# Edge keys of a graph layer handled once for two groups of edges

## The diff under test

One fetch of 64 key rows serves two groups. The pointers, the turn on TensorE and the conversion on VectorE are done for 64 windows at once, in the even group (turn: in the last quarter of the odd group). The key tiles lose their slots.

```diff
-            def fetch_keys(s, g):
-                pool.wait_ge(keys_pointed, g + 1)
+            def fetch_keys(i):
+                pool.wait_ge(keys_pointed, i + 1)
...
-                pool.indirect_dma_start(out=raw_keys[0:WG, s, :, :].rearrange("p e k -> p (e k)"), out_offset=None,
+                pool.indirect_dma_start(out=raw_keys[0:LW, :, :].rearrange("p e k -> p (e k)"), out_offset=None,
...
-                    pool.wait_ge(keys_turned, g + 1)
-                    pool.sem_inc(taken, 1)
-                    fetch_keys(1 - s, g + 1)
+                    if s == 0:
+                        pool.wait_ge(keys_turned, i + 1)
+                        pool.sem_inc(taken, 1)
+                        fetch_keys(i + 1)
...
-            nc.vector.tensor_copy(key_idx[:, :], window_row[:, 0:SLOTS]).then_inc(keys_pointed, SLOTS)
+            nc.vector.tensor_copy(key_idx[:, :], window_row[:, 0:1]).then_inc(keys_pointed, 1)
...
-                    dve.wait_ge(keys_turned, g + 2)
-                    dve.wait_ge(mix_read, g * Q + 1)
-                    nc.vector.tensor_copy(key_idx[:, s:s + 1], window_row[:, bass.ds(g + 2, 1)]).then_inc(keys_pointed, 1)
+                    if s == 0:
+                        dve.wait_ge(keys_turned, i + 1)
+                        dve.wait_ge(mix_read, g * Q + 1)
+                        nc.vector.tensor_copy(key_idx[:, :], window_row[:, bass.ds(i + 1, 1)]).then_inc(keys_pointed, 1)
...
-                        if q == Q - 1:
-                            pe.wait_ge(keys_in[1 - s], (i + (1 + s)) * 16)
-                            turn_keys(1 - s)
+                        if q == Q - 1 and s == SLOTS - 1:
+                            pe.wait_ge(keys_in, (i + 2) * 16)
+                            turn_keys()
```

More of the change, by code:

```diff
@@ L667, in prepare_sorted @@
         start, last = sb("node_start", [P, J]), sb("node_last", [P, J])
-        part, first_of = sb("last_part", [P, J]), sb("first_of_window", [P, WG])
+        part, first_of = sb("last_part", [P, J]), sb("first_of_window", [P, SLOTS, SLOTS * WG])
         drop = sb("drop_any", [P, T])
@@ L679, in _ @@
                                     pattern=[[1, P]], channel_multiplier=-1).then_inc(tri, 1)
-            nc.gpsimd.memset(first_of[:, :], 0.0).then_inc(tri, 1)
+            nc.gpsimd.memset(first_of[:, :, :], 0.0).then_inc(tri, 1)
             nc.gpsimd.memset(window_row[:, :], 0).then_inc(tri, 1)
             pool.wait_ge(tri, 5)
-            nc.gpsimd.affine_select(out=first_of[:, :], in_=first_of[:, :], compare_op=ALU.not_equal, fill=2.0, base=0,
-                                    pattern=[[-WD, WG]], channel_multiplier=1).then_inc(tri, 1)
+            for k in range(SLOTS):
+                nc.gpsimd.affine_select(out=first_of[:, k, :], in_=first_of[:, k, :], compare_op=ALU.not_equal, fill=2.0, base=k * P,
+                                        pattern=[[-WD, SLOTS * WG]], channel_multiplier=1).then_inc(tri, 1)
         @block.sync
@@ L755, in _ @@
             dve.wait_ge(summed, 2)
-            step(nc.vector.tensor_copy(window_row[:, 0:J], b.banks[0:WG, 2, 0:J]))
+            step(nc.vector.tensor_copy(window_row[:, 0:J // SLOTS], b.banks[0:SLOTS * WG, 2, 0:J // SLOTS]))
             dve.wait_ge(keyed, 2)
@@ L760, in _ @@
         def _(pe):
-            pe.wait_ge(tri, 6)
+            pe.wait_ge(tri, 5 + SLOTS)
             nc.tensor.matmul(b.banks[:, 0, 0:J], below[:, :], b.in_deg[:, :], start=True, stop=True)
@@ L764, in _ @@
             pe.wait_ge(counted, 1)
-            nc.tensor.matmul(b.banks[0:WG, 2, 0:J], first_of[:, :], start[:, :], start=True, stop=True).then_inc(summed, 1)
+            for k in range(SLOTS):
+                last = nc.tensor.matmul(b.banks[0:SLOTS * WG, 2, 0:J // SLOTS], first_of[:, k, :],
+                                        start[:, :].rearrange("p (i s) -> p s i", s=SLOTS)[:, k, :],
+                                        start=(k == 0), stop=(k == SLOTS - 1))
+            last.then_inc(summed, 1)
 def messages_and_counts(nc, b, edges, same, window_row, tail, counted_edges):
@@ L775, in messages_and_counts @@
     QC, QW = G // Q, WG // Q
+    LW = SLOTS * WG
     with ExitStack() as ctx:
@@ L780, in messages_and_counts @@
         attrs_in = [sem(f"attrs_in{s}") for s in range(SLOTS)]
-        keys_in = [sem(f"keys_in{s}") for s in range(SLOTS)]
+        keys_in = sem("keys_in")
         sums_out = [sem(f"sums_out{s}") for s in range(SLOTS)]
@@ L796, in messages_and_counts @@
         carry = sb("last_run_sums", [P, DH])
[L797 to L802, removed]
+        key_idx = sb("key_idx", [LW, 1], I32)
+        raw_keys = sb("raw_keys", [P, P, 2])
+        keys = sb("window_keys", [P, LW], BF16)
+        local = sb("local_keys", [P, LW])
+        odd, weight = sb("odd_target", [P, LW]), sb("target_weight", [P, LW])
+        window_at_i, window_at = sb("window_at_int", [P, LW], I32), sb("window_at", [P, LW])
         out_int, out_low, out_high = sb("out_int", [P, WC], I32), sb("out_low", [P, WC]), sb("out_high", [P, WC])
@@ L812, in messages_and_counts @@
         T_BANK, S_BANK, M_BANK, C_BANK = 0, 1, 2, (4, 5, 6, 7)
-        KEYS_AT = 400
+        KEYS_AT = 384
         n_loops = J // SLOTS
@@ L820, in _ @@
             nc.gpsimd.iota(iota_i[:, :], pattern=[[1, WC]], base=0, channel_multiplier=0).then_inc(filled, 1)
-            nc.gpsimd.iota(window_at_i[:, :], pattern=[[WC, WG]], base=0, channel_multiplier=0).then_inc(filled, 1)
-            def fetch_keys(s, g):
-                pool.wait_ge(keys_pointed, g + 1)
+            nc.gpsimd.iota(window_at_i[:, :], pattern=[[WC, LW]], base=0, channel_multiplier=0).then_inc(filled, 1)
+            def fetch_keys(i):
+                pool.wait_ge(keys_pointed, i + 1)
                 pool.sem_inc(taken, 1)
-                pool.indirect_dma_start(out=raw_keys[0:WG, s, :, :].rearrange("p e k -> p (e k)"), out_offset=None,
+                pool.indirect_dma_start(out=raw_keys[0:LW, :, :].rearrange("p e k -> p (e k)"), out_offset=None,
                                         in_=b.dram.keys.rearrange("e (k a) -> (e k) a", a=1),
-                                        in_offset=bass.IndirectOffsetOnAxis(ap=key_idx[:, s:s + 1], axis=0)).then_inc(keys_in[s], 16)
+                                        in_offset=bass.IndirectOffsetOnAxis(ap=key_idx[:, 0:1], axis=0)).then_inc(keys_in, 16)
             pool.wait_ge(filled, FILLS)
-            fetch_keys(0, 0)
+            fetch_keys(0)
             with pool.Fori(0, n_loops) as i:
@@ L888, in _ @@
             nc.vector.memset(carry[:, :], 0.0).then_inc(filled, 1)
-            nc.vector.memset(raw_keys[:, :, :, :], 0.0).then_inc(filled, 1)
+            nc.vector.memset(raw_keys[:, :, :], 0.0).then_inc(filled, 1)
             dve.wait_ge(filled, 8)
@@ L919, in _ @@
                     nc.vector.tensor_copy(idx[:, 1 - s, :], edges.src[:, bass.ds((g + 1) * G, G)]).then_inc(indexed, 1)
-                    dve.wait_ge(keys_turned, g + 2)
-                    dve.wait_ge(mix_read, g * Q + 1)
-                    nc.vector.tensor_copy(key_idx[:, s:s + 1], window_row[:, bass.ds(g + 2, 1)]).then_inc(keys_pointed, 1)
-                    part_keys = b.banks[:, M_BANK, KEYS_AT:KEYS_AT + WG]
-                    nc.vector.tensor_scalar(odd[:, s, :], part_keys, float(P), None, ALU.is_ge).then_inc(local_made, 1)
@@ L925, in _ @@
[L925 to L930, removed]
@@ L931, in _ @@
-                    nc.vector.tensor_scalar(weight[:, s, :], odd[:, s, :], HIGH - 1.0, 1.0, ALU.mult, ALU.add).then_inc(local_made, 1)
-                    nc.vector.tensor_scalar(base[:, :], base[:, :], float(WG * WC), None, ALU.add).then_inc(local_made, 1)
-                    dve.wait_ge(local_made, (g + 1) * KEY_STEPS)
+                    if s == 0:
+                        dve.wait_ge(keys_turned, i + 1)
+                        dve.wait_ge(mix_read, g * Q + 1)
+                        nc.vector.tensor_copy(key_idx[:, :], window_row[:, bass.ds(i + 1, 1)]).then_inc(keys_pointed, 1)
+                        part_keys = b.banks[:, M_BANK, KEYS_AT:KEYS_AT + LW]
+                        nc.vector.tensor_scalar(odd[:, :], part_keys, float(P), None, ALU.is_ge).then_inc(local_made, 1)
+                        nc.vector.scalar_tensor_tensor(out=local[:, :], in0=b.banks[:, M_BANK, KEYS_AT + LW:KEYS_AT + 2 * LW],
+                                                       scalar=base[:, :], in1=window_at[:, :], op0=ALU.subtract,
+                                                       op1=ALU.subtract).then_inc(local_made, 1)
+                        dve.wait_ge(local_made, i * KEY_STEPS + 2)
+                        nc.vector.scalar_tensor_tensor(out=keys[:, :], in0=odd[:, :], scalar=float(-P), in1=part_keys,
+                                                       op0=ALU.mult, op1=ALU.add).then_inc(local_made, 1)
+                        nc.vector.tensor_scalar(weight[:, :], odd[:, :], HIGH - 1.0, 1.0, ALU.mult, ALU.add).then_inc(local_made, 1)
```

(33 more changed lines are left out.)

## The program it belongs to

```python
h = relu(layernorm(x))
# layer 0: a message for each edge, summed by target
m = relu(concat([h[src], edge_attr]) @ w1a + b1a)
s = segment_sum(m @ w1b + b1b, dst)
x = x + mlp(concat([h, s / max(count, 1)]))
# layer 1: ten steps of
f = 0.9 * dst_norm * segment_sum((f * src_norm)[src], dst) + 0.1 * feat0
```

## Baseline

| | us |
|---|---|
| time, median of 3 (lowest to highest) | 8549.01 (8544.97 to 8551.15) |
| profiled execution: time / span | 8552.49 / 8550.2 |
| busy in the span: PE / PEld / DVE | 6355.8 / 3980.0 / 2934.7 |
| busy in the span: ACT / POOL | 1244.8 / 1733.6 |
| busy from 1000 to 2000 us, in the changed loop: PE / DVE / ACT / POOL | 495.54 / 448.42 / 316.88 / 485.43 |
| granted clock of PE from 1000 to 2000 us, share of full | 0.63 |

### One profiled run, no edit

How to read it: one execution, slowest core, us unless ns; L and a number is a source line. 1 busy time by engine, 2 the same in 40 slices (tenths; PEclk the granted TensorE clock), 3 DMA queues, 4 the chain that set the end, 5 groups by cost and what they waited for, 6 DMA issues and landing times. The chain is left out here.

```text
span 8550.2 us, 229052 instructions
## 1 busy us (share of the span) xinstructions
PE 6355.8 (74%) x88693; PEld 3980.0 (47%) x88693; DVE 2934.7 (34%) x10208; ACT 1244.8 (15%) x2755; POOL 1733.6 (20%) x1799
## 2 busy tenths in 40 slices
PE   5834444544445444542799999999999999999998
PEld 4634444444444444431455555555555555555554
DVE  4744444444444444442422222222222222222222
ACT  0023333333333333330100000000000000000000
POOL 0044444444444444444000000000000000000000
PEclk9976666666666666665799999999999999999999
DMA  2022233223222322231199989998999899989997
GB/s 76 8 75 80 79 88 83 80 79 90 81 80 79 91 80 80 81 99 21 62 374 355 373 344 373 357 374 343 373 355 375 343 373 353 377 339 371 355 375 294
DMA packets 838880, 1853.12 MB, mean 217 GB/s; under 512 B 273998, under 2 KB 391854, under 8 KB 838142
## 3 DMA queue, kind: packets, MB, share of 16 engines
q1 hardware_dynamic: 782302, 1817.76, 57.2%
q0 software_dynamic: 56480, 33.86, 2.6%
HBM read 1607.32 MB, written 256.86 MB: 218 GB/s over the span
## 5 line engine op out<-in xcount | busy, mean ns | idle before, releaser
L1342 PE MATMUL banks_fast<-count_ring_fast,feature_parts_fast 128*32 128x512 fp8e3 x70560 | 3888.3, 380 | 16.8 <-issue 16.8
L1342 PEld LDWEIGHTS banks_fast<-count_ring_fast,feature_parts_fast 128*32 128x32 bf16 x70560 | 1866.2, 97 | 1926.3 <-issue 26.4
L1080 PE MATMUL banks_fast<-w1a_b1a_fast,turn_fast 49*128 49x96 f32 x3136 | 431.8, 422 | 1677.3 <-ACT turn_fast L997 1024.7
L845 POOL DMA_INDIRECT rows_fast<-row_table,idx_fast x1568 | 1492.4, 952 | 477.9 <-issue 477.9
L1080 PEld LDWEIGHTS banks_fast<-w1a_b1a_fast,turn_fast 49*128 49x128 f32 x3136 | 342.0, 299 | 1774.3 <-issue 997.7
L1292 DVE TENSOR_TENSOR scaled_fast<-banks_fast,target_gain_fast 128x128 f32<-128x128 f32 (+1 forms) x250 | 72.3, 289 | 2758.0 <-PE banks_fast L1349 2758.0
L941 DVE TENSOR_SCALAR window_place_hot_fast<-iota_wide_fast,local_keys_fast,target_weight_fast 128x196 bf16<-128x196 f16 x3136 | 921.0, 335 | 0.0
L937 DVE TENSOR_TENSOR window_src_hot_fast<-iota_by_windows_fast,window_keys_fast 128x1024 bf16<-128x1024 bf16 x392 | 270.9, 691 | 1773.7 <-remote 1640.5
L989 ACT CAST count_stage_fast<-banks_fast 128x392 uint16<-128x392 f32 x1568 | 753.6, 514 | 548.5 <-PE banks_fast L1047 281.0
L1047 PE MATMUL banks_fast<-window_place_hot_fast,window_src_hot_fast 128*128 128x196 bf16 x3136 | 786.9, 350 | 2.1 <-issue 1.9
L1052 PE MATMUL banks_fast<-window_place_hot_fast,window_src_hot_fast 128*128 128x196 bf16 x3136 | 771.9, 345 | 0.0
(11 more groups left out here) (229 smaller groups left out, 2498.1 us busy)
## 6 DMA issues: line engine op xcount, KB each, us to landing
count_ring_fast<-edge_counts SPq DMA_DIRECT2D x1680, 896.0 KB, 8.5
edge_counts<-count_stage_fast SPq DMA_DIRECT2D x100, 1568.0 KB
running_sums<-run_sums_fast SPq DMA_DIRECT2D x100, 768.0 KB
rows_fast<-row_table,idx_fast POOLq DMA_INDIRECT x1568
rows_fast<-attrs_padded SPq DMA_DIRECT2D x98, 128.0 KB
attrs_padded<-in_edge_attr SPq DMA_DIRECT2D x1, 12500.0 KB, 42.5
head_counts_fast<-edge_counts SPq DMA_DIRECT2D x1, 3136.0 KB, 10.1
raw_keys_fast<-edge_keys,key_idx_fast POOLq DMA_INDIRECT x99
```

What stands on the lines that cost most here:

```text
L845: pool.indirect_dma_start(out=rows[:, s, c, 0:DN], out_offset=None, in_=b.dram.table, in_offset=bass.IndirectOffsetOnAxis(ap=idx[:, s, c:c ...
L1080: last = nc.tensor.matmul(b.banks[:, M_BANK + k % 2, k // 2 * DH:(k // 2 + 1) * DH], turn[at:at + DI + 1, q % 2, (k // 2) * P:(k // 2 + 1) ...
L1342: last = nc.tensor.matmul(b.banks[at:at + DN, bank, 0:cols], parts[:, side, j, k * DN:(k + 1) * DN], matrix.bitcast(FP8), start=(term < ST ...
```

## On the chip

The edit cost 6.2% of the run time.

| us | before | after |
|---|---|---|
| median (lowest to highest), eight runs each | 8550.72 (8544.97 to 8553.77) | 9074.28 (9068.62 to 9098.96) |
| profiled execution: time / span | 8552.49 / 8550.2 | 9077.68 / 9075.8 |

The kernel is slower: the ratio is 1.0619, with a 95% interval of 1.0608 to 1.0631. That is 523.6 us more, or 10.7 us in each of the 49 pairs of groups. The forecast was 8815 us, with a range up to 9040 us: the direction came, the size did not.

The account below looks back on a forecast made before the run. No engine was taken as full; GpSimd set the beat at about 34.2 us per group. Terms per pair summed to 74 us in place of 68.3; 5.5 us more in 49 pairs, about 270 us, gave 8815 us, range 8670 to 9040.

Parts of the forecast that it names:

- the order and the idle TensorE: GpSimd's queue: key fetch ahead of the even group's row gathers, so rows start late and TensorE idles for a burst.
- two bursts of gathers: GpSimd, each pair: two bursts of row gathers of 20.1 us back to back.
- the dropped key buffer: Key fetch: without the second buffer, pair i+1's pointer is written only after the last relu of group 2i-1.
- the price of the second burst: Even group: first half runs under the second burst; 3.0 us after the last gather until the engines go on.
- the rest of the even group and the store: Even group's end: about 8 us for its rest, about 5 us until the store ScalarE waits for has landed.
- the odd group: Whole odd group with no burst beside it: some 15 us, estimated from 8.9 us for half a group.
- pointer write to first gather: Start of each pair on GpSimd: 2.6 us from the pointer write to the first gather.
- The strongest way to the other side: Even group finishes under the second burst; pair some 62 us, time 8240 us; chance of faster 0.07.

Follow-up runs that it names:

- run 14: Not a follow-up run: in "the group had run 14 us beside one burst", said of the kernel before, "run" is a verb and 14 us a duration.

## Review

### Why the forecast had the direction right and the size wrong

**The main cause.** The key fetch for the next pair of groups stands ahead of the even group's row gathers in GpSimd's order. After the change its pointer is written only when the group before has done its last relu, so those rows are gathered too late to be ready, and the gathers of the odd group follow them back to back, beside the even group's work. TensorE then waits 23.6 us in each pair for them (945.0 us in 40 waits), a wait that the kernel before did not have. Two runs show it from both sides. The kernel before, with its own key handling and only the even gathers held back to that point, took 9036.16 us, 467 us more than the 8569.15 us of the kernel before on that chip; the change as a whole costs 523.6 us. The changed kernel with the fetch put behind the even gathers took 8421.25 us, 1.7% less than that.

"Double-buffer for performance: Overlap DMA with compute", says the Trainium skill (Trainium Kernel Development and Optimization, Best Practices). The row tiles keep their two slots through the change, and TensorE waits 23.6 us for rows all the same: the order of issue took the overlap away.

**Right: the order and the idle TensorE.** The prediction named this order, the late pointer and the idle TensorE, and put the two bursts of gathers (one for each group) at 40.2 us back to back; they took 39.63 us.

**Right only in part: the dropped key buffer.** The prediction put the late pointer down to the loss of the second key slot. With one slot and the fetch behind the gathers the loss is gone, so one slot is harmful only together with that order. Whether a second slot would repair the changed order was not tried.

**Wrong: the price of the second burst.** The prediction let the first half of the even group run under the second burst, and added 3.0 us from the last gather until VectorE goes on with the third quarter of the group's one-hot matrices, as the kernel before had it (2016.40 to 2019.38). It was 7.81 us (2018.00 to 2025.81). VectorE's third quarter needs four counts of TensorE. In the kernel before the fourth ran beside the burst, and the 3.0 us were what was left of a late release:

```profile
2011.59 0.55 PE L1047 MATMUL banks_fast<-window_place_hot_fast,window_src_hot_fast 128*128 128x196 bf16 x2
```

In the kernel after only three were done, by about 2004.6 us, and then nothing followed on TensorE for 19 us. ScalarE cast the second count only at 2018.55 us, and the copy of turned rows behind it in its order began only at 2023.37 us, though TensorE had turned them by 2003.93 us. That copy released TensorE's next step at 2023.79 us, and the fourth count began at 2024.89 us. The step that failed is the one that carried over a remnant of 3.0 us, measured where the group had run 14 us beside one burst and TensorE had begun seven counts; under a second burst right behind the first it began three in 18 us. Without any gathers beside it the same stretch, from the first turned rows to VectorE's third quarter, took 5.5 us in place of 25.5 us, and the kernel, with the messages of the odd groups left out, 8089.02 us.

**Wrong: the rest of the even group and the store.** 8 us were forecast for the rest of the even group and 5 us for the wait until its store had landed, 13 us in all; from VectorE's third quarter to ScalarE's start of the odd group it was 16.03 us (2025.81 to 2041.84). ScalarE ended the casts of the even group at 2034.43 us, after 8.6 us, and the wait for the store of counts was then 7.4 us (304.1 us in 41 waits). The forecast had taken the 5.2 us that this wait left idle in the kernel before.

**Too dear: the odd group.** 15 us were forecast from a half group at a granted clock of 0.50, in which a pair of count matmuls took 0.53 us; it took 13.23 us, with a granted clock of 0.85 and such pairs at 0.33 us for most of it. By luck this took 1.8 us off the 7.8 us that the two terms above had missed.

| term, us per pair | forecast | measured |
|---|---|---|
| pointer write to first gather | 2.6 | 2.15 |
| two bursts of gathers | 40.2 | 39.63 |
| last gather until VectorE goes on | 3.0 | 7.81 |
| rest of the even group, store | 13 | 16.03 |
| odd group | 15 | 13.23 |
| sum | 73.8 | 78.85 |

The 5.05 us between the sums are about 247 us in 49 pairs, nearly all of the 259 us by which the measured 9074.28 us lies above the forecast of 8815 us. The strongest way to the other side, an even group that finishes under the second burst and a pair of some 62 us, did not come; in the run with no gathers beside that group a pair took 59.4 us.

**Open.** What in GpSimd's gathers holds the others is not settled, nor why the second burst let three counts through where the burst of the kernel before let seven. Held are the steps of ScalarE and VectorE that wait for TensorE; VectorE's own work ran beside the first burst at its usual 0.3 us each. Also open are the 57 us between the change (523.6 us) and the held-back gathers alone (467 us), each against its own runs of the kernel before (8550.72 and 8569.15 us).

### What to carry to other kernels

On an engine that issues in order, look at what stands behind each wait: a wait that is harmless for its own transfer can take the lead from every later one. When fetches are merged to save issues, write down for each of the other streams on that queue which event it now starts after, and compare that with the group it is meant to prefetch for. A remnant of a stall, read at the end of a burst, is a price only for the phase in which it was read; where the burst will meet another phase, work out how far the group will be when the burst ends, and give that a wide range: the progress beside a burst was seven counts in 14 us in one kernel and three in 18 us in the other.

### What the hardware showed that was not expected

Sixteen indirect gathers of GpSimd in a row, 1.25 us apart, delay the work that follows on TensorE though their traffic is small: DMA was 9% busy (14 GB/s) while ScalarE's cast began 15.9 us after the matmuls it reads, where it began 0.65 us after them with no gathers beside it. With sixteen plain copies of the same shape from SyncE, issued in 7.46 us, the first half of the even group took as long as with none, 5.7 us in the median of 40 pairs.

A gather's end in the profile is not the landing of its rows: the last one of the even burst ends at 1998.04 us (1997.09 + 0.95), and TensorE starts on them at 1999.56 us, 1.5 us later. The Trainium skill says so too (Perfetto Trace Analysis, DMA Instruction — SWDGE (GPSIMD)): the end shown is that of writing the descriptors, not of moving the data. The trace agrees in that TensorE could use the rows only 1.5 us after that end.

One fetch of 64 key rows took 0.91 us on GpSimd, one of 32 rows in the kernel before 1.38 us. The number of rows does not explain this: in the kernel before with its even gathers held back, a fetch of 32 rows took 0.88 us right behind a burst of gathers (at 2049.79 us) and 1.38 us after a wait (at 2083.89 us).
